# Weight loads in another place, and identity products on TensorE where it waits

## What was changed

It has these parts:

- SP issues the load of `wqkv` once queries, keys and values of all pairs of the first layer are made, ahead of the last two token stores. It then issues one expert weight load as soon as the experts of the tiles are known, waits for the tables and the lists, and issues the token reads, with the other three first weight loads behind the second, third and fourth of them.
- `wo1` has a semaphore of its own; PE's product of value biases and `wo1` stands ahead of the count. DVE makes the repeated biases in the middle of the first layer.
- Result rows and gates, and the six quantizing steps, stand in DVE's list of the expert tiles (rounds 2, and 3 to 8).
- PE multiplies the identity by itself into bank g, which nobody reads: 26 times ahead of the first tile, 48 times ahead of the second layer, 8 times ahead of the last two maximum turns and 11 times ahead of the last three outputs.

```diff
@@ block.sync
-            sp.dma_start(wo1[:], a["wo1"]).then_inc(attn1_w_in, 16)
+            sp.dma_start(wo1[:], a["wo1"]).then_inc(wo1_in, 16)
...
+            for name in ("q_made", "k_made", "v_made"):
+                sp.wait_ge(LS[0][name], PAIRS)
+            sp.dma_start(wqkv[:], a["wqkv1"]).then_inc(attn1_w_in, 16)
             store_tokens(PAIRS - 2)
             store_tokens(PAIRS - 1)
-            sp.wait_ge(LS[0]["v_made"], PAIRS)
-            sp.dma_start(wqkv[:], a["wqkv1"]).then_inc(attn1_w_in, 16)
-            sp.wait_ge(tables_made, 1)
             sp.wait_ge(table_chain, 9)
...
-            for t in range(2):
-                load_w1(t)
+            load_w1(0)
+            sp.wait_ge(tables_made, 1)
             sp.wait_ge(rows_listed, 32 * PAIRS)
             for t in range(TOKENS_AHEAD):
                 tokens_of(t)
-            for t in range(2, W1_SLOTS):
-                load_w1(t)
+                if 0 < t < W1_SLOTS:
+                    load_w1(t)
@@ block.vector
+            def spread_v_bias():
+                dve.tensor_tensor(v_rows1[:], v_bias1[:].unsqueeze(2).broadcast_to([128, KC, T]),
+                                  ones[:, 0:T].unsqueeze(1).broadcast_to([128, KC, T]), ALU.mult).then_inc(v_rows_made, 1)
...
             def stats2(p):
+                if p == PAIRS // 2 and S is LS[0]:
+                    spread_v_bias()
...
-            c(dve.tensor_tensor(lexp_w, onehot[:], shift_e[0:T].unsqueeze(1).broadcast_to([T, B, E]), ALU.mult))
...
-            for i, dst in enumerate((f1, f2[:])):
-                raw = f_raw[i][:]
-                fw(dve.tensor_scalar(raw, raw, f_inv[:, i:i + 1], MAGIC, ALU.mult, ALU.add))
-                fw(dve.tensor_scalar(raw, raw, -MAGIC, 1.0, ALU.add, ALU.min))
-                fw(dve.tensor_scalar(dst.rearrange("p c n -> p (c n)"), raw, -1.0, None, ALU.max))
...
+                if s == 2:
+                    result_rows_and_gates()
+                if 3 <= s < 9:
+                    quantize_weights((s - 3) // 3, (s - 3) % 3)
@@ block.tensor
+            def idle_products(n):
+                for _ in range(n):
+                    mm(banks["g"][:, 0:128], ident, ident, start=True, stop=True)
...
+            pe.wait_ge(wo1_in, 16)
+            pe.wait_ge(v_rows_made, 1)
+            for c in range(KC):
+                ins = mm(banks["d"][0:T, 0:D], v_rows1[:, c, :], wo1[:, c, :], start=c == 0, stop=c == KC - 1)
+            ins.then_inc(v_rows_projected, 1)
             pe.wait_ge(slots_made, PAIRS)
             mm(banks["a"][:, 0:E], cb[0:T, CB.at("ones")], seen[:], start=True, stop=True).then_inc(counted, 1)
...
             pe.wait_ge(expert_w_in, 16 * 3)
             pe.wait_ge(tables_made, 1)
             pe.wait_ge(table_chain, 9)
+            idle_products(26)
...
-            pe.wait_ge(attn1_w_in, 16 * 4)
+            pe.wait_ge(attn1_w_in, 16 * 3)
+            idle_products(48)
             pe.wait_ge(clears_done, 7)
...
             def turn_max(p):
+                if p >= PAIRS - 2:
+                    idle_products(8)
                 pe.wait_ge(F["zmax_made"], p + 1)
...
             def ffn_out(p):
+                if p >= PAIRS - 3:
+                    idle_products(11)
                 pe.wait_ge(F["z_int"], p + 1)
```

More of the change, by code:

```diff
@@ L322, in program @@
         attn1_w_in = sem("attn1_w_in")
+        wo1_in = sem("wo1_in")
         rows_stored = sem("rows_stored")
@@ L786, in _ @@
             steps(act, TPAIRS, 2, tiles)
-            act.wait_ge(attn1_w_in, 16 * 4)
+            act.wait_ge(attn1_w_in, 16 * 3)
             S, BK, order = LS[1], BS[1], BANKS1
@@ L1108, in _, with quantize_weights @@
             dve.reciprocal(f_inv[:], f_mean[:]).then_inc(ffn_scales_made, 1)
-            c(dve.tensor_tensor(lexp_w, onehot[:], shift_e[0:T].unsqueeze(1).broadcast_to([T, B, E]), ALU.mult))
[L1112 to L1122, removed]
-            fw = Chain(dve, ffn_w_chain, 0, 6)
-            dve.wait_ge(ffn_scales_made, 1)
-            for i, dst in enumerate((f1, f2[:])):
-                raw = f_raw[i][:]
-                fw(dve.tensor_scalar(raw, raw, f_inv[:, i:i + 1], MAGIC, ALU.mult, ALU.add))
-                fw(dve.tensor_scalar(raw, raw, -MAGIC, 1.0, ALU.add, ALU.min))
-                fw(dve.tensor_scalar(dst.rearrange("p c n -> p (c n)"), raw, -1.0, None, ALU.max))
-            fw.end()
-            dve.wait_ge(attn1_w_in, 16 * 4)
+            fw = Chain(dve, ffn_w_chain, 0, 6)
+            def quantize_weights(i, step):
+                raw, dst = f_raw[i][:], (f1, f2[:])[i]
+                if step == 0:
+                    dve.wait_ge(ffn_scales_made, 1)
+                    fw(dve.tensor_scalar(raw, raw, f_inv[:, i:i + 1], MAGIC, ALU.mult, ALU.add))
+                elif step == 1:
+                    fw(dve.tensor_scalar(raw, raw, -MAGIC, 1.0, ALU.add, ALU.min))
+                else:
+                    fw(dve.tensor_scalar(dst.rearrange("p c n -> p (c n)"), raw, -1.0, None, ALU.max))
+            dve.wait_ge(attn1_w_in, 16 * 3)
             dve.wait_ge(v_rows_projected, 1)
@@ L1139, in expert, with result_rows_and_gates @@
                 return dve.value_load(expert_i[0:1, bass.ds(t, 1)], min_val=0, max_val=E - 1)
+            def result_rows_and_gates():
+                c(dve.tensor_tensor(lexp_w, onehot[:], shift_e[0:T].unsqueeze(1).broadcast_to([T, B, E]), ALU.mult))
+                c(dve.tensor_reduce(yrow[:], lexp_w, X, ALU.add))
+                c(dve.tensor_tensor(yrow[:], slot[:], yrow[:], ALU.subtract))
+                c(dve.tensor_copy(yrow_i[:], yrow[:]))
+                dve.wait_ge(logits_exp, 1)
+                c(dve.tensor_reduce(gate[:], lexp[:], X, ALU.add))
+                dve.reciprocal(gate[:], gate[:]).then_inc(gates_made, 1)
+                c.end()
             def bias_hidden(t, k):
@@ L1164, in tiles @@
                     bias_out(2 * (s - 1), 0, 16 * (s - 1))
+                if s == 2:
+                    result_rows_and_gates()
+                if 3 <= s < 9:
+                    quantize_weights((s - 3) // 3, (s - 3) % 3)
             steps(dve, TPAIRS, 2, tiles)
+            fw.end()
             S, BK, order = LS[1], BS[1], BANKS1
@@ L1640, in _ @@
             mm(banks["b"][:, 0:2], ones, f_abs[:], start=True, stop=True).then_inc(ffn_abs_added, 1)
-            pe.wait_ge(attn1_w_in, 16 * 4)
-            pe.wait_ge(v_rows_made, 1)
-            for c in range(KC):
-                ins = mm(banks["d"][0:T, 0:D], v_rows1[:, c, :], wo1[:, c, :], start=c == 0, stop=c == KC - 1)
-            ins.then_inc(v_rows_projected, 1)
             pe.wait_ge(expert_w_in, 16 * 3)
```

## The program it belongs to

```python
h = concat([tokenize(x), txt], axis=1)                 # [32, 69, 256]
h = h + attention0(layernorm(h))
t = layernorm(h).reshape(-1, 256)                      # 2208 tokens
probs = softmax(t @ Wr + br)
expert = argmax(probs)                                 # one of 8 per token
out = relu(t @ W1[expert] + b1[expert]) @ W2[expert] + b2[expert]
h = h + out * max(probs)
h = h + attention1(layernorm(h))                       # qkv = x @ c_attn_w + c_attn_b
h = h + ffn1(layernorm(h))
def bit_linear(x, w):                                  # used twice in ffn1
    return act_quant(x) @ weight_quant(w).T            # rows scaled by max|x|, w to -1, 0, 1
def ffn1(x):
    return bit_linear(silu(depthwise_conv1d(bit_linear(x, w1))), w2)
```

## Where the time went without the edit

| what | value |
|---|---|
| runs | 851.19 us median (847.95, 851.19, 851.23) |
| profiled execution | 851.59 us, span 849.8 us |
| mean granted TensorE clock | 0.926 |
| PE busy | 747.7 us, 88% of the span |
| DVE busy | 596.8 us, 70% |
| ACT busy | 440.9 us, 52% |
| POOL busy | 380.1 us, 45% |
| chain that ended last | PE 57%, DVE 23%, issue 11%, DMA 5% |

### Profiler output for the unedited kernel

One profiled execution on the slowest core, in us unless ns is written; L12 is line 12 of the kernel. 1 busy time (PEld: TensorE's weight loads), 2 busy tenths in 40 slices (PEclk: granted clock), 3 DMA queues, 4 the chain that ended last, 5 costly groups with the idle time before them and its releaser, 6 DMA issues.

```text
span 849.8 us, 20777 instructions
## 1 busy us (share of the span) xinstructions
PE 747.7 (88%) x7153; PEld 687.6 (81%) x7153; DVE 596.8 (70%) x1446; ACT 440.9 (52%) x1047; POOL 380.1 (45%) x515
## 2 busy tenths in 40 slices
PE   4999999999999962799994999999999999999533
PEld 3999999999999951699983898888888888888422
DVE  0467776777777767132321468899999999999993
ACT  1454455444445432122222657777777777776551
POOL 1434554545555441222205676466666666643000
PEclk9999999999999985699995999899999999999755
DMA  5325321100000206477730000000000000000000
GB/s 173 100 62 203 62 58 15 26 9 9 8 9 15 59 8 91 141 216 222 211 92 19 12 11 9 8 16 15 15 15 15 16 15 15 15 10 10 11 7 14
DMA packets 27441, 43.27 MB, mean 51 GB/s; under 512 B 10550, under 2 KB 21723, under 8 KB 26827
## 3 DMA queue, kind: packets, MB, share of 16 engines
q1 hardware_dynamic: 17930, 33.03, 14.9%
q0 software_dynamic: 5808, 5.63, 2.8%
q10 hardware_dynamic: 3600, 3.28, 1.1%
HBM read 34.04 MB, written 7.88 MB: 49 GB/s over the span
## 4 chain that ended last, share of the span: by engine, by line
PE 57%; DVE 23%; issue 11%; DMA 5%; ACT 2%; POOL 1%; SPq 1%; DVEq 0%; ACTq 0%; POOLq 0%
PE bank_h L1512 5%; PE bank_b L1474 5%; PE bank_e L1486 4%; PE bank_f L1486 4%; PE bank_d L1512 4%; PE bank_g L1497 4%; PE bank_e L1668 3%; PE bank_c L1523 3%; PE bank_f L1668 3%; PE bank_c L1680 3%; PE bank_c L1463 3%; PE bank_a L1463 2%; PE bank_d L1680 2%; DVE diff L925 2%; DVE w L1225 2%
## 5 line engine op out<-in xcount | busy, mean ns | idle before, releaser
L483 POOL TENSOR_TENSOR qbd<-qt,consts_f 128x560 f32<-128x560 f32 x128 | 163.3, 1281 | 184.9 <-PE bank_e L1486 96.5
L632 ACT ACTIVATE pt<-bank_g 69x448 f32<-69x448 f32 x128 | 69.5, 543 | 34.7 <-PE bank_h L1497 33.4
L626 ACT ACTIVATE prob<-diff 112x345 f32<-112x345 f32 x128 | 62.1, 485 | 39.2 <-DVE diff L925 39.1
L1512 PE MATMUL bank_h<-values,pt 69*69 69x68 f32 x1024 | 76.3, 229 | 3.0 <-ACT pt L641 3.0
L1512 PEld LDWEIGHTS bank_h<-values,pt 69*69 69x69 f32 x1024 | 71.8, 145 | 3.5 <-ACT pt L632 3.5
L1512 PEld LDWEIGHTS bank_d<-values,pt 69*69 69x69 f32 x1024 | 70.5, 143 | 2.2
L1486 PEld LDWEIGHTS bank_e<-kt,qbd 128*112 128x112 f32 x640 | 71.0, 178 | 1.4
L1512 PE MATMUL bank_d<-values,pt 69*69 69x68 f32 x1024 | 71.8, 226 | 0.0
L1497 PE MATMUL bank_g<-consts_f,prob 112*69 112x112 f32 x512 | 71.5, 262 | 0.0
L1486 PEld LDWEIGHTS bank_f<-kt,qbd 128*112 128x112 f32 x640 | 71.1, 178 | 0.0
L1486 PE MATMUL bank_e<-kt,qbd 128*112 128x69 f32 x640 | 70.9, 258 | 0.0
(11 more groups left out here) (203 smaller groups left out, 1888.7 us busy)
## 6 DMA issues: line engine op xcount, KB each, us to landing
w<-in_w SPq DMA_DIRECT2D x25, 512.0 KB, 3.9
w<-in_w SPq DMA_DIRECT2D x1, 4096.0 KB, 14.8
patches<-in_patches SPq DMA_DIRECT2D x16, 222.0 KB, 2.6
expert_results<-prob ACTq DMA_DIRECT2D x25, 128.0 KB, 3.6
expert_rows<-x SPq DMA_DIRECT2D x16, 138.0 KB
out<-h SPq DMA_DIRECT2D x16, 138.0 KB
f_raw<-in_f SPq DMA_DIRECT2D x2, 1024.0 KB, 8.3
wqkv<-in_wqkv SPq DMA_DIRECT2D x2, 768.0 KB
```

The costliest lines, as they stand in the source:

```text
L483: pool.tensor_tensor(qbd[u % 2][:], q.broadcast_to([128, NG, HPB, QG]), head_mask.unsqueeze(1).unsqueeze(3).broadcast_to([128, NG, HPB, QG ...
L626: act.activation(prob[u % 2][:], diff[u % 2][:], ACT.Exp, scale=DH ** -0.5).then_inc(S["prob_made"], 1)
L632: act.activation(pt[u % 2][:, :, 0:4, :].rearrange("t h g q -> t g h q"), banks["g"][0:T, 0:4 * SR].rearrange("t (g h q) -> t g h q", g=4, ...
L1512: ins = mm(heads_out[b][:, hd * (DH + 1):(hd + 1 + AHEAD) * (DH + 1)], pt[u % 2][:, i, :, :].rearrange("k g q -> k (g q)")[:, 0:T], values ...
```

## A guess before measuring

PE bounds the expert tiles and DVE the stretch from 536 to 789, so gains lie at the joints: 4.5 + 4.8 + 0.2 + 3.3 = 12.8 off 851.6 gives 838.8, or 838.5 against the median; eight in ten, 833.5 to 846.

## On the chip

The kernel now needs 0.63% less time.

| | before | after |
|---|---|---|
| median | 849.76 us (846.76 to 851.31, 7 runs) | 844.13 us (842.15 to 845.46, 7 runs) |
| ratio | | 0.9937, interval 0.9918 to 0.9956 |
| profiled execution | 851.59 us, span 849.8 | 845.46 us, span 843.6 |
| mean granted clock | 0.926 | 0.952 |
| PE busy | 747.7 us | 773.1 us |

The change wins 5.6 us, where 12.8 of the profiled execution's time were forecast. PE is busier by 25 us: the products that nobody reads take 32.6 us, and the rest of its work takes about 7 us less than before. So its share of busy time says nothing here; the joints do.

What follows compares the result with a forecast made beforehand.

Steps and rivals of the forecast that it cites:

- Lists: Ahead of the expert tiles: last list lands at 332.6, first tile starts at 340.5 instead of 345.05, saving 4.5 us.
- The sign set for it: Ahead of the tiles: the prediction is wrong if the last list lands later than 334; 332.6 was expected.
- The gather: POOL's row gather ahead of the first tile: 3.3 us, between 2.9 before and 3.7 in steady tiles.
- 26 products: Ahead of the tiles: start at 330.7, end at 338.8 to 340.3, about when the data arrives (340.5).
- The tiles start warm: First tile: two hidden products and three turns run at the raised clock, saving 4.8 us, bounds 1.4 and 4.8.
- the steps moved into the tiles: DVE's result rows, gates and six quantizing steps in the expert tiles: cost nothing, else up to 1.3 us per step.
- the value-row product: PE's 1.95 us product moved ahead of the count: delays the table 0.45 us, costs nothing behind the later lists.
- the second layer's start: After 48 products: POOL, not PE, paces the fill, so a warm clock brings 0.2 us, bounds 0 and 3.6.
- the tail: Last outputs: 8 and 11 products warm the clock, saving 3.3 us, one output product missed; bounds -4.4 and +4.4.
- A: Ahead of the tiles: one early load holds the last list to 335.6, first tile near 344.5; 847.5 us, chance 0.15.
- B: All joints: the clock does not answer to identity products, so 8.5 us are lost; 860 us, chance 0.05.
- C: Second layer's start: PE paces the fill, so a warm clock brings all of its 3.6 us; 835.1 us, chance 0.12.

Runs made afterwards that it cites:

- the reads-first run: Changed kernel with expert loads 1 to 3 issued behind all four token reads and 44 products instead of 26 ahead of the tiles: 840.63 us, ratio 0.9906.
- the run with 50 products: Changed kernel with 50 identity products instead of 26 ahead of the first tile: 842.23 us, ratio 0.9930 to the kernel before.
- the run with 58: Changed kernel with 58 identity products instead of 48 ahead of the second layer: 845.12 us, ratio 0.9957 to the kernel before.

## Review

### Why the prediction was wrong

Predicted 838.5 us, with 833.5 to 846; measured 844.13. The range held it; the gain came out at less than half.

*Lists, 4.5 us: the step that failed.* The list's landing was taken at 6.1 us, out of "5.5 for a second write of its pair with no weight load beside it, 7.6 for one in whose wait a 1 MB load began". It took 8.06. The 7.6 was put down to its load, the 5.5 to having none. But both had one: 1 MB went out 4.0 us into the wait of the first, and 1 MB 4.4 us into that of the second, which was issued at 285.15:

```profile
289.59 0.45 SPq L417 DMA_DIRECT2D patches<-in_b  x1
```

So the two rows don't differ by a load. The 7.6, the second write of the first pair, takes 7.4 to 7.8 us in every trace with packed entries and 2.5 to 4.4 with spread ones, with the same load behind it. The error lies in the view, too: the earlier trace rows gives one minimum, median and maximum for two kinds of writes, and no row of the last seconds alone was read. The kernel before holds one of 6.6 us at 306.34 with no weight load in its wait, and one of 8.6 us at 319.31 with the 768 KB load right behind it. Read so, they would have said that most of the wait belongs to the lists themselves. The term was undersized by 2.0 us. The sign set for it, a landing later than 334, stayed away (333.17) only because the write was issued 1.4 us sooner than before.

*The gather, in the same term.* It was taken at 3.3 us "(2.9 before, 3.7 in the steady tiles)" and took 5.09. The text let the loads "follow the token reads" and didn't ask what is issued next to them in their new place: loads 1 to 3 go out at 336.2, 338.3 and 340.5, around the gather at 337.7. Undersized by 1.8 us, shown by the reads-first run. Together 3.8 of the 4.5 us; the token read (2.95, forecast 3.0), SP and POOL's start were right in this trace, though the first token read took 2.0 to 4.9 us over all of them.

*26 products.* They started 1.6 us before the forecast moment, and the clock rose 3.3 us after the start (2.8 to 4.4 in the ten traces with such products), where the trace before had suggested 4.3 to 7.2. So they ended at 336.67, not at 338.8 to 340.3.

*The tiles start warm, 4.8 us.* Nothing came, since the data was late and the products early; the text's own sign, "PE is idle over 2 us between the products and the first tile", came true with 6.2 us. The size was too large as well: 1.7 to 4.1 us by the run with 50 products.

*Right:* the steps moved into the tiles cost nothing (first to last result 89.4 us, 89.6 before); the value-row product, 1.96 us on PE, held back the count by 0.3 us, behind the cover of the late list, as forecast (it stands in the chain of waits of six kernels, the five changed ones with spread entries and the one with 44 products); the second layer's start is not paced by PE (0.2 us forecast, at most that with a warm clock); the tail gave 3.56 us in the trace for a forecast of 3.3, and 2.6 alone on the kernel before, and one of its three output products was missed (3.26 us at 824.53), as was assumed. Its parts add up to 4.25, not 4.4, which the 3.3 leaves room for. The tail is also the only part of the measured 5.6 us that the runs show clear of noise.

*Rivals.* The measured 844.1 lies between the forecast's 838.5 and A's 847.5, and what happened is nearest to A: a late list, a cold first tile. Its mechanism, one load that holds the list, is worth 0.6 to 1.7 us of it, against a single trace without a load, and the load waits longer for the list than the list for it (7.7 to 9.2 us with packed entries, 3.4 to 3.8 with spread ones). The Trainium skill's rule behind A (page "DMA: Bandwidth & Descriptors", section "Queues, rings and completion order", an increment lands behind earlier writes of the same DMA engine) agrees in sign with 6.35 us without a load against 6.99 to 8.06 with one. B falls: products of the identity do raise the clock and hold it (48 in 10.88 us). C falls by the run with 58.

### What to carry to other kernels

Ask of a median which kinds it mixes: here the one DMA on the path was always of the slow kind. A transfer that leaves one wait must be put into the order of issue at its new place, since it lengthens what it now lies beside. Filling an idle TensorE paid here only where the filling reached up to the real work and not past it. Entries of a scattered list a few words apart made the last list write land 4.4 to 6.5 us sooner in every kernel, but the whole time showed it only on top of the change (0.9901 against 0.9937 with intervals that overlap, and clearly with the reads first, 0.9878 to 0.9851), not on the kernel before (1.0019): what a stage wins must be looked for in the median again.

### What the runs showed of the hardware that was not expected

- Indirect writes of 69 entries of four bytes land after 2.6 us in the median where the entries are 16 bytes or more apart, 4.6 at most but for one of 6.6 with a 768 KB load issued 0.1 us behind it. Packed at four bytes, the seconds of a pair, issued 1.5 us behind the firsts, land after 3.4 to 9.1 us (median 5.5 in the kernel before), and a 512 KB load issued 2.5 us behind the last of them takes 7.7 to 9.2 us in place of 3.4 to 3.8.
- A gather of 128 rows that takes 2.9 us takes 4.4 to 5.1 with one weight load of 512 KB issued 0.7 to 2.9 us ahead of it and another 0.4 to 1.5 us behind it.
- Products of the identity with itself raise the clock as others do: 2.8 to 4.4 us after the first of them ahead of the tiles (ten traces), and where PE then stood idle it was back down 2.4 to 2.7 us after the last (three traces).
- In the middle of the second layer, which no experiment touches, the granted clock falls at most once, for 3.4, 6.8 or 10.2 us. The stretch from the third pair's gather to the last pair's head turn is 322.4 to 323.0 us in the four traces with no fall, 323.1 with 3.4 us (two), 322.9 to 324.2 with 6.8 (four) and 324.5 to 327.8 with 10 (four). Where the fall lasts 10 us the stretch is 1.5 to 5.4 us longer than with none, so stages that are 4 us shorter need not show in one execution's time.
